# Scores of four heads as fp32 products on four row groups, in banks shared with the turned probabilities

## The diff under test

K and Q stay unsplit and plain fp32, with the four heads on four groups of 32 partitions. The scores of four heads for one block of queries are four products over 32 rows each, issued together into four banks; the turned probabilities of a head then go into that head's bank. The next four scores wait until all four banks are copied out. The stacking DMAs and the subtractions for the low parts are gone. The other work is laid anew between the turns; half of V is made one batch later; logits and ranks get a bank half of their own; VectorE copies 8 of 16 turned units where it copied 5.

```diff
-DVE_TURNS = (0, 6, 11, 13, 14)
+DVE_TURNS = (1, 3, 5, 7, 9, 11, 13, 15)
...
-        k_flat = (sb("k_hi", [P, S], F32R), sb("k_lo", [P, S], F32R))
-        q_flat = (sb("q_hi", [P, S], F32R), sb("q_lo", [P, S], F32R))
-        k_stack = [sb(f"k_stack{i}", [P, KVH, S], F32R) for i in range(2)]
-        q_stack = [sb(f"q_stack{i}", [P, KVH, S], F32R) for i in range(2)]
+        kT = [sb(f"kT{i}", [P, S]) for i in range(2)]
+        qT = [sb(f"qT{i}", [P, S]) for i in range(2)]
...
-        score_ps = ps("score_ps", [P, 2, S])
-        pT_ps = ps("pT_ps", [P, 2, S])
+        s_ps = ps("s_ps", [P, KVH, S])
         a_ps = ps("a_ps", [P, 2, S])
         y_ps = ps("y_ps", [P, S])
-        o_bank = ps("o_bank", [P, HALVES, HQ * P])
-        invT_ps = y_ps[:, 0:HQ * P]
+        o_bank = ps("o_bank", [P, S])
+        invT_ps, o_ps = y_ps[:, 0:HQ * P], o_bank[:, 0:HQ * P]
+        logit_ps, rank_ps = (o_bank[:, S // 2 + i * NT * E:S // 2 + (i + 1) * NT * E] for i in range(2))
...
-        A_STEPS = [("c", 0), ("c", 1), ("c", 2), ("c", 3), ("k", 0),
-                   ("x", 0), ("x", 1), ("x", 2), ("x", 3), ("q", 0), ("v", 0)]
-        A_AT = [[0], [1], [2], [3], [4, 5], [6], [7], [7], [8], [9, 10], [12, 13, 14, 15]]
-        A_OUT = [1, 2, 3, 4, 6, 7, 8, 8, 9, 11, 16]
+
+        A_STEPS = [("x", 0), ("x", 1), ("x", 2), ("x", 3), ("c", 0), ("c", 1), ("c", 2), ("q", 0), ("c", 3),
+                   ("k", 0), ("v", 0)]
+        A_AT = {2: [("x", 0, 0), ("x", 1, 0)], 3: [("x", 2, 0), ("x", 3, 0)], 6: [("c", 0, 0)],
+                7: [("c", 1, 0), ("q", 0, 0), ("c", 2, 0), ("q", 0, 1)], 8: [("c", 3, 0)],
+                11: [("k", 0, 0)], 12: [("k", 0, 1)], 15: [("v", 0, 0)]}
+        A_OUT = [2, 2, 3, 4, 6, 7, 8, 8, 9, 13, 16]
...
-        T_INV = [9, 17]
-        T_TURN = [10, 18]
-        T_WEIGH = [11, 18]
-        T_INVT = [11, 19]
-        T_MULT = [12, 20]
-        T_Y = [13, 15, 21, 23]
-        T_LN2 = [18, 26]
-        T_XT = [28, 29, 30, 31]
-        T_XT_OUT = [t + 1 for t in T_XT]
-        T_L4, T_L4_OUT, T_LOGIT = 33, 34, 35
-        T_GATE, T_CHOSEN, T_EITHER, T_RATIO, T_INFO, T_RANK, T_SLOT = 36, 37, 38, 39, 40, 41, 42
+            q, h = divmod(u, KVH)
+            return q, h, q // HQ, q % HQ
...
+        T_INV = [6, 14]
+        T_WIDE = [7, 15]
+        T_TURN = [7, 16]
+        T_INVT = [8, 17]
+        T_WEIGH = [9, 17]
+        T_MULT = [10, 18]
+        T_Y = [11, 13, 19, 21]
+        T_LN2 = [15, 23]
+        T_XT = [26, 27, 28, 30]
+        T_XT_OUT = [26, 27, 29, 31]
+        T_L4, T_L4_OUT, T_LOGIT = 31, 32, 33
+        T_GATE, T_CHOSEN, T_EITHER, T_RATIO, T_INFO, T_RANK, T_SLOT = 34, 35, 36, 37, 38, 41, 42
...
-        RING = [("A", 0, 0), ("A", 1, 1), ("A", 2, 0), ("A", 3, 1), ("C", 0, 0), ("A", 4, 1), ("A", 5, 0), ("A", 6, 1),
-                ("A", 7, 0), ("A", 8, 1), ("A", 9, 0), ("R", 0, 1), ("A", 10, 0),
-                ("X", 0, 1), ("X", 1, 1), ("X", 2, 1), ("X", 3, 1)]
+        RING = [("x", 0, 0), ("x", 1, 1), ("x", 2, 0), ("x", 3, 1), ("late", 0, 1), ("c", 0, 0), ("c", 1, 1),
+                ("q", 0, 0), ("c", 2, 1), ("c", 3, 1), ("X", 0, 0), ("X", 1, 0), ("k", 0, 1), ("X", 2, 0),
+                ("X", 3, 0), ("v", 0, 1)]
...
-                    if nxt and s == A_OUT[J_K] + 1:
-                        stack(n, k_stack[1 - par], k_flat, (0, 1, 0, 1), J_K, k_stacked)
-                    if nxt and s == A_OUT[J_Q] + 1:
-                        stack(n, q_stack[1 - par], q_flat, (0, 0, 1, 1), J_Q, q_stacked)
...
+                    if main and s % KVH == 0:
+                        for u in range(s, s + KVH):
+                            h = u % KVH
+                            act.wait_ge(masked, b * UNITS + u + 1)
+                            nc.scalar.activation(probs[:, h], probs[:, h], ACT.Exp, bias=row_min[:, h],
+                                                 scale=-1.0, accum_out=row_sum[:, u:u + 1]).then_inc(exped, 1)
+                    if main and s % KVH == 2:
+                        for u in range(s - 2, s + 2):
+                            if u not in DVE_TURNS:
+                                _, h, half, i = unit(u)
+                                act.wait_ge(turned, b * UNITS + u + 1)
+                                since(act, weighed, (b - 1) * HALVES + half + 1)
+                                nc.scalar.activation(pT_sb[:, half, h, :, i * P:(i + 1) * P],
+                                                     s_ps[:, h].rearrange("p (t r) -> p t r", t=NT), ACT.Copy)\
+                                    .then_inc(pT_act, 1)
...
-                    if main:
-                        q, h, _, _ = unit(s)
-                        since(dve, scored, b * UNITS + s + 1, passed)
-                        since(dve, turned, b * UNITS + s - 3, passed)
-                        nc.vector.tensor_tensor_reduce(probs[:, s % 4], score_ps[:, s % 2], mask_bias[:, q], -SCALE,
-                                                       1e30, ALU.add, ALU.min, row_min[:, s % 4]).then_inc(masked, 1)
+                    if main and s % KVH == 0:
+                        since(dve, scored, b * NT + s // KVH + 1, passed)
+                        for u in range(s, s + KVH):
+                            q, h, _, _ = unit(u)
+                            nc.vector.tensor_tensor_reduce(probs[:, h], s_ps[:, h], mask_bias[:, q], -SCALE,
+                                                           1e30, ALU.add, ALU.min, row_min[:, h]).then_inc(masked, 1)
...
+            def turn_unit(b, u):
+                h = u % KVH
+                pe.wait_ge(exped, b * UNITS + u + 1)
+                for t in range(NT):
+                    last = turn(s_ps[:, h, t * P:(t + 1) * P], probs[:, h, t * P:(t + 1) * P])
+                last.then_inc(turned, 1)
 
             def emit(b, par, main, prev, prev2, nxt):
                 n = b + 1
                 lives = main, prev, prev2
                 for s in range(UNITS):
...
-                    if main:
-                        q, h, _, _ = unit(s)
+                    if main and s % KVH == 0:
+                        q = s // KVH
                         if s == 0:
-                            pe.wait_ge(k_stacked, (b + 1) * STACKS)
-                            pe.wait_ge(q_stacked, (b + 1) * STACKS)
-                        since(pe, masked, b * UNITS + s - 1)
-                        nc.tensor.matmul(score_ps[:, s % 2], q_stack[par][:, h, q * P:(q + 1) * P], k_stack[par][:, h],
-                                         start=True, stop=True).then_inc(scored, 1)
-                    if it := due(s, b, par, lives, [u + 2 for u in range(UNITS)]):
-                        u, bb, _ = it
-                        pe.wait_ge(exped, bb * UNITS + u + 1)
-                        if u >= 2:
-                            await_turned(pe, bb, u - 2)
+                            pe.wait_ge(a_hi, b * NA + J_K + 1)
+                            await_turned(pe, b - 1, UNITS - 1)
                         else:
-                            await_turned(pe, bb - 1, UNITS + u - 2)
-                        for t in range(NT):
-                            last = turn(pT_ps[:, u % 2, t * P:(t + 1) * P], probs[:, u % 4, t * P:(t + 1) * P])
-                        last.then_inc(turned, 1)
+                            await_turned(pe, b, s - 1)
+                        for h in range(KVH):
+                            rows = slice(h * HD, (h + 1) * HD)
+                            last = nc.tensor.matmul(s_ps[:, h], qT[par][rows, q * P:(q + 1) * P], kT[par][rows],
+                                                    start=True, stop=True)
+                        last.then_inc(scored, 1)
+                    if main and s % KVH == 2:
+                        turn_unit(b, s - 2)
+                        turn_unit(b, s - 1)
...
+                    if main and s == T_LATE:
+                        ring_free(pe, "late", 0, b)
+                        v_tiles(ring_bank("late", 0), NT // 2).then_inc(late_made, 1)
+                    for what, k, part in A_AT.get(s, []) if nxt else []:
+                        prepare(n, what, k, part)
+                    if it := due(s, b, par, lives, T_XT):
+                        q, bb, _ = it
+                        pe.wait_ge(xn2_set, bb * NT + q + 1)
+                        ring_free(pe, "X", q, b)
+                        for c in range(ND):
+                            last = turn(ring_bank("X", q)[:, c * P:(c + 1) * P], xn2[:, q, c * P:(c + 1) * P])
+                        last.then_inc(xn2T_made, 1)
+                    if main and s % KVH == 2:
+                        turn_unit(b, s)
+                        turn_unit(b, s + 1)
...
```

More of the change, by code:

```diff
@@ L189, in attention_phase @@
         a_hi = sem("a_hi")
-        a_lo = sem("a_lo")
+        late_made = sem("late_made")
+        late_out = sem("late_out")
         scored = sem("scored")
@@ L220, in attention_phase @@
         info_step = sem("info_step")
```

(144 more changed lines are left out.)

31 lines of the change are left out of this document (7 added, 24 removed).

## The computation

```python
q_g = q.reshape(b, s, KVH, G, HD).sum(axis=3)          # query heads summed to 4
scores = jnp.einsum('bhsd,bhad->bhsa', q_g, k)          # 512 x 512 for each of 4 heads
scores = jnp.where(mask[None, None, :, :], scores, -jnp.inf)
attn = jax.nn.softmax(scores / HD ** 0.5, axis=-1)
out = jnp.einsum('bhsa,bhad->bhsd', attn, v)
x = x + jnp.tanh(g_xattn[0]) * (out @ Wo)
# then: logits of 8 experts, top 2, and the experts' two products over gathered rows
```

## Where the time went without the edit

| what | value |
| --- | --- |
| median time of 3 executions | 2620.25 us (2616.7 to 2620.82) |
| profiled execution, its time | 2623.73 us |
| its span | 2622.0 us |
| attention and routing, about | 0 to 735 us |
| 150 to 650 us: TensorE busy | 445.95 of 500 us |
| 150 to 650 us: VectorE, ScalarE, GpSimd busy | 313.33, 318.50, 248.87 us |
| 150 to 650 us: exponentials of a unit (16 a batch) | 184, so 11.5 batches, 43.5 us each |
| 150 to 650 us: DMA share | 0.62 |
| 735 to 2622 us: TensorE busy | 1831.10 of 1887 us |

### Profiler output for the unedited kernel

One profiled execution on the slowest core, in us unless ns is written; L12 is line 12 of the kernel. 1 busy time (PEld: TensorE's weight loads), 2 busy tenths in 40 slices (PEclk: granted clock), 3 DMA queues, 4 the chain that ended last, 5 costly groups with the idle time before them and its releaser, 6 DMA issues.

```text
span 2622.0 us, 40626 instructions
## 1 busy us (share of the span) xinstructions
PE 2456.2 (94%) x13121; PEld 2033.3 (78%) x13121; DVE 928.0 (35%) x2086; ACT 1087.8 (41%) x2051; POOL 570.4 (22%) x872
## 2 busy tenths in 40 slices
PE   5889888989848999999999999999999999999998
PEld 3656666666626898899889889988988988898897
DVE  2556565666533224123212311421331142133111
ACT  2656666666624334234333423432342243343222
POOL 2234545455461111011111101111110111110000
PEclk8999999999968999999999999999999999999999
DMA  9655656665415224113312411421240142133101
GB/s 191 186 171 156 178 159 175 161 186 164 132 58 154 65 45 116 34 33 109 70 29 57 106 29 33 121 62 25 69 104 19 33 136 47 29 81 81 13 12 16
DMA packets 205636, 238.75 MB, mean 91 GB/s; under 512 B 44784, under 2 KB 112144, under 8 KB 205456
## 3 DMA queue, kind: packets, MB, share of 16 engines
q1 hardware_dynamic: 183264, 194.30, 26.5%
q0 software_dynamic: 22192, 42.15, 9.3%
HBM read 142.86 MB, written 59.98 MB: 77 GB/s over the span
## 4 chain that ended last, share of the span: by engine, by line
PE 69%; DMA 0%; DVE 0%; ACT 0%; POOL 0%; issue 0%; SPq 0%; POOLq 0%; DVEq 0%; ACTq 0%
PE h_ps L67 11%; PE h_ps L69 11%; PE h_ps L68 11%; PE y_ps L69 11%; PE y_ps L68 11%; PE y_ps L67 11%; PE t_ps L1216 1%; DMA b_rows<-in_b 0%; POOL out_rows L1098 0%; POOLq L908 0%; ACT y_sb L1126 0%; DVE xT_lo L1159 0%; SPq L1028 0%; DVE w_lo L1165 0%; SPq L1030 0%
## 5 line engine op out<-in xcount | busy, mean ns | idle before, releaser
L1142 ACT ACTIVATE h<-h_ps,b1T 128x384 f32<-128x384 f32 (+1 forms) x384 | 237.1, 617 | 1167.5 <-PE h_ps L69 1167.5
L1190 DVE TENSOR_TENSOR h_lo<-h,h_hi 128x384 fp32r<-128x384 f32 (+1 forms) x384 | 232.0, 604 | 1282.1 <-ACT h_hi L1143 1282.1
L67 PE MATMUL h_ps<-xT_hi,w_lo 128*128 128x384 f32 (+1 forms) x1536 | 545.9, 355 | 3.0 <-DVE xT_lo L1159 1.5
L69 PE MATMUL h_ps<-xT_hi,w_hi 128*128 128x384 f32 (+1 forms) x1536 | 545.9, 355 | 0.0
L68 PE MATMUL h_ps<-xT_lo,w_hi 128*128 128x384 f32 (+1 forms) x1536 | 544.2, 354 | 0.0
L67 PE MATMUL y_ps<-w_hi,h_lo 128*128 128x512 f32 x1280 | 505.3, 395 | 0.0
L69 PE MATMUL y_ps<-w_hi,h_hi 128*128 128x512 f32 x1280 | 503.2, 393 | 0.0
L68 PE MATMUL y_ps<-w_lo,h_hi 128*128 128x512 f32 x1280 | 502.1, 392 | 0.0
L1098 POOL DMA_INDIRECT out_rows<-y_sb,give x80 | 131.7, 1646 | 882.6 <-ACT y_sb L1126 865.6
L67 PEld LDWEIGHTS h_ps<-xT_hi,w_lo 128*128 128x128 f32 x1536 | 289.1, 188 | 36.6 <-issue 5.5
L68 PEld LDWEIGHTS h_ps<-xT_lo,w_hi 128*128 128x128 f32 x1536 | 289.1, 188 | 30.9
(11 more groups left out here) (121 smaller groups left out, 2437.6 us busy)
## 6 DMA issues: line engine op xcount, KB each, us to landing
staged<-in_w SPq DMA_DIRECT2D x256, 256.0 KB, 2.9
ctx_sb<-in_ctx SPq DMA_DIRECT2D x16, 1024.0 KB, 6.1
x_sb<-in_x SPq DMA_DIRECT2D x16, 1024.0 KB, 7.3
x_again<-in_x SPq DMA_DIRECT2D x64, 256.0 KB, 4.1
out_rows<-x SPq DMA_DIRECT2D x64, 256.0 KB, 3.0
xn_table<-xn SPq DMA_DIRECT2D x64, 256.0 KB, 2.5
k_stack<-k_hi SPq DMA_DIRECT2D x128, 64.0 KB
k_stack<-k_lo SPq DMA_DIRECT2D x128, 64.0 KB
```

The costliest lines, as they stand in the source:

```text
L67: nc.tensor.matmul(out, w_lo, x_hi, start=start, stop=False)
L69: return nc.tensor.matmul(out, w_hi, x_hi, start=False, stop=stop)
L1142: nc.scalar.activation(h[:, g % 2, 0:n], h_ps[:, g % 2, 0:n], ACT.Relu, bias=bias)
L1190: nc.vector.tensor_tensor(h_lo[:, g % 2, 0:n], h[:, g % 2, 0:n], h_hi[:, g % 2, 0:n].bitcast(F32), ALU.subtract).then_inc(h_lo_set, 1)
```

## Timing with the edit

The kernel now needs 1.7% less time.

The changed kernel takes 2574.2 us, median of 4 executions (2572.72 to 2577.76), against 2620.16 us for the kernel before: ratio 0.9827, 95% interval 0.9814 to 0.984. It is 46 us, 1.8%, faster.

What follows compares the result with a forecast made beforehand. TensorE was taken to set the attention phase's pace. Per batch 2.6 + 0.9 - 1.5 = 2.0 us, up to 1 us more, some 2.5 us x 16 = 40 us saved: 2580 us, 2535 to 2650 in 8 of 10 cases.

Steps and rivals of the forecast that it cites:

- The wait for the last DMA of the stacked Q, 2.6 us a batch, is removed: Attention phase: TensorE's largest named wait, 30.0 us over 11.5 batches, goes away, saving 2.6 us a batch.
- TensorE sets the pace, as it is busy 446 of 500 us: Attention phase: TensorE, busy 446 of 500 us, sets the pace at 43.5 us a batch.
- Four row groups overlap, so four scores cost 1.06 us: Scores in attention: four plain fp32 products on four row groups take 1.06 us together, 4.2 us a batch.
- That gains 0.9 us a batch over the fp32r scores of before: Scores in attention: 16 fp32r scores at 0.32 us, 5.1 us a batch, become 4.2 us, a gain of 0.9.
- A chain of masks, exponentials and turns adds about 1.5 us of waits a batch: Between a block's scores and the next: a chain near 8 us adds TensorE waits of about 1.5 us a batch.
- the sum: Attention, per batch: 2.6 + 0.9 - 1.5 = 2.0 us, up to 1 us more from short waits; some 2.5 us.
- Row groups one after another, near 2690 us: Scores in attention, strongest opposing case: four scores cost 3.4 us, 8.7 us a batch more; kernel ends near 2690 us.

## Review

### Why the prediction was right, and where it was not

The prediction was 2580 us, within 2535 to 2650; 2574.2 us came. The total was right, and partly by luck: the mechanism behind its largest term was another, and two things that it left out nearly cancelled.

**Main cause.** The largest part of the gain is that SyncE no longer issues 32 DMAs of 64 KB a batch, one after another in its program order, to stack K and Q. In the kernel before it spends 20 of 43 us a batch on that, with the loads of the next batch behind them. Without those DMAs (and with scores of a fixed tile) the kernel before fell by 36 us (ratio 0.9866, 0.9849 to 0.9882); with the same bytes in 8 DMAs and all waits kept it fell by 32.5 us (0.9872, 0.9853 to 0.9892). The changed kernel with its plain fp32 scores replaced by fp32r scores of a fixed tile had the ratio 0.9794 (0.9774 to 0.9813), against 0.9827 with its own scores. By these ratios the stacking is about 35 us, the new order of the work with what fell away in it some 19 us, and the form of the scores costs some 9 us of it, the last two give or take 7 us. The starts of the expert phase, from one trace each, say the same more roughly: 793.64 us before, 762.14 without the DMAs, 733.68 with the new order too and fp32r scores, 745.47 in the changed kernel, which makes 31.5, 28.5 and 11.8 us. What in the new order gives its part was not taken apart.

**The wait for the last DMA of the stacked Q, 2.6 us a batch, is removed.** The size was about right (2.6 x 16 = 42 us against 36 measured), the reason was not. With that wait alone taken out, and all DMAs left, the kernel took 2625.51 us against 2626.25: nothing. TensorE's idle time moved to other releasers, because the next load of x still stood behind Q's stack, and VectorE's wait for x grew from 12.6 to 52.4 us in 450. The step that failed is reading a releaser as a price. The 23.0 us in which SyncE issues both stacks and four transfers between them lie in both ways from one batch to the next that the traces show. One way goes through the stacked tiles: 18.5 us from the first scores of a batch to the low part of the next K, the 23.0 us, and 2.0 us until the last DMA has landed and the next scores start, some 43.5 us. The other goes through x, which is issued next; it is read from VectorE's wait, as no run moved the load of x alone.

The Trainium skill's page "DMA: Bandwidth & Descriptors", in "Anatomy of one DMA — SWDGE (gpsimd) path", says that DMA engines do not wait on semaphores; the wait happens on the issuing sequencer before dispatch. That section follows a DMA issued by GpSimd; those here are issued by SyncE. The trace agrees as far as it shows: SyncE, not a DMA engine, stands up to 8.2 us for K's low part, and the load of x, which needs nothing of it, is issued after.

**TensorE sets the pace, as it is busy 446 of 500 us.** It did not. With TensorE's products left as they were and only the stacking DMAs gone, an undisturbed batch went from 43.4 to 40.2 us.

**Four row groups overlap, so four scores cost 1.06 us.** Right: 1.07 us, and 3.62 to 3.69 us when all four read one row group, with the kernel then at 2776 us. The Trainium skill's page "TensorE: Matmul & The Clock Gate", in "Part 3: Packing small matmuls — row/col tiling", states a speedup of 3.07 for four tiles of 32 rows and 512 columns. Here, with plain fp32 in two instructions each, it is 3.4; the measurement decides.

**That gains 0.9 us a batch over the fp32r scores of before.** Wrong, and of the wrong sign. The old score was priced at 0.32 us by the distance of two starts, where it stood alone between other work. Four in a row cost 1.01 to 1.21 us, and the changed kernel with fp32r scores is faster than with its own (0.9794 against 0.9827, from two chips; the intervals only just part), by 0.2 to 0.5 us in an undisturbed batch. What the new form buys is that no stack has to be made.

**A chain of masks, exponentials and turns adds about 1.5 us of waits a batch.** Too dear. Each part cost what was said (mask 0.69 + 0.08, exponential 0.71 + 0.19 us), but the work laid between covered nearly all: in undisturbed batches TensorE waits once, 0.9 us, for ScalarE's copy of another tile. Its idle time fell from 50 to 24 us in 450.

**What the sum left out.** It had 2.5 us a batch; an undisturbed batch gained 4.4 us (43.4 to 39.0), 1.9 us x 16 = 30 us more. Against this stand stalls in the loop over batches, which has two batches in its body: in the changed kernel the four batches behind a branch back took 42.1, 44.7, 50.7 and 42.9 us, 24 us in sum above 39.0. In the kernel before the same batches took 43.2 to 43.6 us, as any other: its slower pace covered the stalls. That is borne out by the kernel before without its stacking DMAs, where these batches took 46.4 to 51.4 us against 40.2 for the others, and with 8 DMAs in place of 32, where they took 46.8 to 49.9. So two omissions of much the same size cancelled, and that is why the total was so near. That the branch back causes them is shown for the three shorter ones, 12.7 us: with the loop written out they were gone, and the expert phase started 19.2 us earlier. Of the longest 8.2 of 11.7 us stayed, from a cause that no run here shows. The whole kernel did not gain from writing out the loop (2584.42 us, ratio 0.9835), as the expert phase grew by 27 us, for a reason that no run here shows either.

**Row groups one after another, near 2690 us.** The strongest way to the other side was priced too low, first by its own sum: 8.7 us a batch more for the scores, less the wait of 2.6, with the chain's 1.5, is 7.6 us x 16 = 122 us, which makes 2742 and not 2690 us. It ended at 2776 us. Serial scores took 3.62 to 3.69 and not 3.4 us, and batches took 51.4 us at first but 54.6 us from the eleventh on, at a granted clock of 0.87.

### What to carry to other kernels

Before a wait for a DMA is priced, look at the issuing engine's own timeline: here 32 small DMAs in one program order held up every load behind them, and taking the wait away gave nothing while they stayed. Count the DMAs before the bytes: here 8 of 256 KB did nearly what dropping all 32 did, 32.5 against 36 us. Price a product in the company it will have, in a row or alone, and ask which stalls a slower pace was hiding: here 33 us came to light when the DMAs went.

### What the runs showed of the hardware that was not expected

- SyncE needed 0.62 us to issue a copy of 64 KB between SBUF tiles, 0.47 to 0.62 us for one of 256 KB, and 0.41 us for a load of 1 MB from memory: the time went by the DMA, hardly by its bytes.
- Behind each of four branches back to the start of a long loop's body VectorE stood 5.8 to 7.6 us with nothing that the profile names as releaser; with the loop written out it did not. GpSimd stood 7.6 us at an indirect DMA in one of these batches, and 6.9 us in the same batch with the loop written out.
- After TensorE had stood 7.2 us behind that, its granted clock was 0.59 on average over 11.5 us, and the same 32 instructions took 3.64 us in place of 1.93.
- With the first phase's loop written out, the second phase, of the same code, took 27 us longer; TensorE stood 14.2 us of that with "issue" as releaser.
